# Powered attention: the recurrence's transposes moved to the numerator's and denominator's PSUM banks, its rows to the end of the same round, and layer norm rows to ScalarE

### Which function is being tuned?

```python
def _L1_attn_ref(hidden_states, Wq, Wk, Wv, Wo, gamma, beta):
    ...
    q = (hidden_states @ Wq.T).reshape(b, t, H, D)      # b, t, H, D = 4, 512, 16, 32
    k = (hidden_states @ Wk.T).reshape(b, t, H, D)
    v = (hidden_states @ Wv.T).reshape(b, t, H, D)
    q = _feature_map(q, gamma, beta)                    # layer norm of x * gamma + beta in each head
    k = _feature_map(k, gamma, beta)
    q = q * D ** (-0.5)
    attn = jnp.einsum('bqhd,bkhd->bhqk', q, k) ** 2
    attn = jnp.where(mask, attn, 0.0)                   # causal
    o = jnp.einsum('bhqk,bkhd->bqhd', attn, v)
    z = jnp.sum(attn, axis=-1)
    o = o / (jnp.swapaxes(z, 1, 2)[..., None] + EPS)
    return o.reshape(b, t, H * D) @ Wo.T

def step(carry, kv_t):                                  # _L1_xattn_ref, scanned over 128 positions
    p, q, o = carry
    kt, vt = kv_t
    no = jnp.maximum(o, u + kt)
    A, E = jnp.exp(o - no), jnp.exp(u + kt - no)
    y = (A * p + E * vt) / (A * q + E)
    no2 = jnp.maximum(w + o, kt)
    A2, E2 = jnp.exp(w + o - no2), jnp.exp(kt - no2)
    return ((A2 * p + E2 * vt, A2 * q + E2, no2), y)

def reference(...):
    x = _layernorm(x + _L0_attn_ref(...), axis=-1)
    x = _layernorm(x + _L0_xattn_ref(...), axis=-1)
    x = _layernorm(x + _L0_ffn_ref(...), axis=-1)
    x = _layernorm(x + _L1_attn_ref(x, ...), axis=-1)             # powered attention
    x = _layernorm(x + _L1_xattn_ref(16, 128, 512, w, u, x, ctx_2048), axis=-1)   # the recurrence
    x = _layernorm(x + _L1_ffn_ref(x, W_g, W_u, W_d), axis=-1)    # ternary FFN
    return x
```

### Which lines change?

- `kx` and `zn` transposes of the first three recurrences leave the ring; they alternate between `ps_num` and `ps_den`, waiting for `o_read` or `excess_ready` (the division's reads), and `weighted` waits until the `kx` banks have been read (`bonus_ready`).
- The keys are turned two in head group 0, one in 1, one in 2 (before: one, two, one), and VectorE's scans and fractions follow in a new order.
- `row_back` stands between the value projections at the end of the same round; VectorE's `z_row` and the statistics of that layer norm follow there, and all four quotients end in the same round.
- VectorE divides and splits head group 3 ahead of the last two quotients; TensorE computes the next round's first query columns ahead of `out_proj(t, 3)` (before: behind it).
- The rows of both layer norms in these rounds are made by ScalarE (`x3_row`, `x4_row`) from a shift that VectorE makes; before, VectorE (x3) and GpSimd (x4) made them. GpSimd's `pow` for x4 is now ahead of `lower_keys`.
- Weights K and O are loaded into buffers of their own at once, both folds come before the low parts, and `scales(0)` moves from head group 2 to 1 in the last round.

```diff
--- before.py
+++ after.py
@@ -1211,7 +1211,6 @@
         w_l_at = nc.sbuf_base - 4 * KT * D * 4
         w_h_at = w_l_at - 4 * KT * D * 4
         xs, res = sb("d_xs", [P, TB, D]), sb("d_res", [P, 2, TB, D])
-        w_raw = [res[:, 0], res[:, 1]]
         xT_h, xT_l = sb("d_xT_h", [P, KT, TOK], F32R), sb("d_xT_l", [P, KT, TOK], F32R)
         xT_at = nc.sbuf_base - 2 * KT * TOK * 4
         qk = sb("d_qk", [P, 2, TOK])
@@ -1235,6 +1234,8 @@
         entry, entry_v = sb("d_entry", [P, 2, TB, EXT]), sb("d_entry_v", [P, 2, TB, EXT])
         p_ext, q_ext = sb("d_p_ext", [P, TB, EXT]), sb("d_q_ext", [P, TB, EXT])
         den, den_inv, zT, vT = (sb("d_den", [P, KT, TB, P]), sb("d_den_inv", [P, 2, TB, P]), sb("d_zT", [P, KT, TB, P]), sb("d_vT", [P, KT, TB, P]))
+        w_raw = [res[:, 0], res[:, 1], zT[:].rearrange("p c b q -> p c (b q)"), vT[:].rearrange("p c b q -> p c (b q)")]
+        shift3, shift4 = sb("d_shift3", [P, TB]), sb("d_shift4", [P, TB])
 
         PART = KT * D * 4
 
@@ -1268,9 +1269,9 @@
             w_fold w_high w_split xT_high xT_split v_ready q_ready k_ready sums_read norms_ready vs_ready
             s_done square_ready masked av_done ln_ready inv_ready excess_ready o_read o_ready oT_high oT_split out_done added x3_ready
             keys_ready entry_ready bonus_ready ev_ready p_ready q_scan part_ready num_ready den_ready den_ln den_inv_ready
-            z_part z_ready zn_read x4_ready tail_full""".split()
+            z_part z_ready zn_read x4_ready tail_full side_full shift3_ready shift4_ready""".split()
         S = {n: sem("d_" + n) for n in names}
-        w_loaded = [sem("d_w_loaded0"), sem("d_w_loaded1")]
+        w_loaded = [sem(f"d_w_loaded{c}") for c in range(4)]
         F = {n: sem("f_" + n) for n in """w_signs xn_ready quant cols_ready xq_ready evacuated g_done u_done y_done g_ready silu_ready
             prod_ready prod_high prod_split added out_stored out_ready last_ready shift_ready""".split()}
         raw_loaded, x4_loaded = [sem("f_raw_loaded0"), sem("f_raw_loaded1")], [sem(f"f_x4_loaded{i}") for i in range(4)]
@@ -1279,21 +1280,18 @@
         block = ctx.enter_context(nc.Block())
 
 
-        TURN = ((0,), (1, 2), (3,), ())
+        TURN = ((0, 1), (2,), (3,), ())
         uses = [("xt", 0, kt) for kt in range(KT)] + [("v", 0, i) for i in range(TB)] + [("q", 0, 0), ("k", 0, 0)]
         for t in range(TG):
             for m in range(KT):
-                uses += [("su", t, m)] + ([("q", t, m + 1)] if m < 3 else [])
-                if t >= 2 and m == 0:
-                    uses += [("zn", t - 2, i) for i in range(TB)]
-                if t:
-                    uses += [("kx", t - 1, c) for c in TURN[m]]
-                if m < 3:
-                    uses += [("k", t, m + 1)]
+                uses += [("su", t, m)] + ([("q", t, m + 1), ("k", t, m + 1)] if m < 3 else [])
             if t + 1 < TG:
                 uses += [("xt", t + 1, kt) for kt in range(KT)] + [("q", t + 1, 0), ("k", t + 1, 0)] + [("v", t + 1, i) for i in range(TB)]
         uses += [("ft", 0, k) for k in range(TURNS)]
         place = {use: n for n, use in enumerate(uses)}
+
+        side = [use for r in range(TG - 1) for use in [("kx", r, c) for c in range(KT)] + [("zn", r, i) for i in range(TB) if r + 2 < TG]]
+        side_place = {use: n for n, use in enumerate(side)}
         emptied = {"xt": (S["xT_split"], 4), "v": (S["v_ready"], 4), "q": (S["q_ready"], 4), "k": (S["k_ready"], 4), "su": (S["sums_read"], 4),
                    "kx": (S["bonus_ready"], 4), "zn": (S["zn_read"], 4), "ft": (F["evacuated"], TURNS)}
 
@@ -1307,6 +1305,8 @@
         tail_place = {use: n for n, use in enumerate(tail)}
 
         def bank(*use):
+            if use in side_place:
+                return (ps_num, ps_den)[use[2] % 2]
             return ps_den if use in tail_place else ring[place[use] % 2]
 
         def ps_u(n):
@@ -1314,6 +1314,15 @@
 
         def claim(pe, *use):
 
+            if use in side_place:
+                kind, r, i = use
+                products = (r + 2) * KT if kind == "zn" else (r + 1) * KT + [i in cs for cs in TURN].index(True)
+                pe.wait_ge(S["o_read" if i % 2 == 0 else "excess_ready"], products)
+                if kind == "zn" and i >= 2:
+                    pe.wait_ge(S["zn_read"], r * TB + i - 1)
+                elif kind == "kx" and r and i < 2:
+                    pe.wait_ge(S["zn_read"], r * TB)
+                return
             if use in tail_place:
                 n = tail_place[use]
                 last = tail[n - 1] if n else None
@@ -1327,10 +1336,12 @@
                 pe.wait_ge(S["excess_ready"], TG * KT)
 
         def filled(instruction, *use):
-            instruction.then_inc(S["tail_full"] if use in tail_place else ring_full[place[use] % 2], 1)
+            instruction.then_inc(S["side_full"] if use in side_place else S["tail_full"] if use in tail_place else ring_full[place[use] % 2], 1)
 
         def await_full(eng, *use):
-            if use in tail_place:
+            if use in side_place:
+                eng.wait_ge(S["side_full"], side_place[use] + 1)
+            elif use in tail_place:
                 eng.wait_ge(S["tail_full"], tail_place[use] + 1)
             else:
                 eng.wait_ge(ring_full[place[use] % 2], place[use] // 2 + 1)
@@ -1347,8 +1358,7 @@
             sp.dma_start(wu[:], wu_dram).then_inc(S["small_loaded"], 16)
             sp.dma_start(ramp[:], w_row_dram.rearrange("(a n) -> a n", a=1).broadcast_to([P, D])).then_inc(S["small_loaded"], 16)
             for c in (K, O):
-                sp.wait_ge(S["w_split"], (c - 1) * KT)
-                sp.dma_start(w_raw[c % 2], w_dram[c]).then_inc(w_loaded[c % 2], 16)
+                sp.dma_start(w_raw[c], w_dram[c]).then_inc(w_loaded[c], 16)
             sp.wait_ge(S["w_split"], 4 * KT)
             for t in range(2):
                 sp.dma_start(res[:, t], x2_dram[t]).then_inc(S["res_loaded"], 16)
@@ -1473,14 +1483,12 @@
                     if t > 0:
                         for c in TURN[m]:
                             entry_values(t - 1, c)
-                    if t >= 2 and m == 1:
-                        ln4.power_step(gps, t - 2)
-                        for i in range(TB):
-                            x4_row(t - 2, i)
                     if t == TG - 1 and m == 0:
                         ln_in.power_step(gps, 0)
                 if t < TG - 1:
                     ln3.power_step(gps, t)
+                    if t:
+                        ln4.power_step(gps, t - 1)
                     lower_keys(t)
 
             def low(n):
@@ -1528,9 +1536,9 @@
                 if c in (Q, K):
                     act.wait_ge(S["w_fold"], 2 + 4 * c)
                 else:
-                    act.wait_ge(w_loaded[c % 2], 16 * (c // 2 + 1))
+                    act.wait_ge(w_loaded[c], 16)
                 for kt in range(KT):
-                    act.activation(w_h[:, c, kt], w_raw[c % 2][:, kt], ACT.Copy).then_inc(S["w_high"], 1)
+                    act.activation(w_h[:, c, kt], w_raw[c][:, kt], ACT.Copy).then_inc(S["w_high"], 1)
 
             def values(t, i):
                 await_full(act, "v", t, i)
@@ -1583,11 +1591,19 @@
                 act.wait_ge(S["den_ln"], n)
                 act.activation(den_inv[:, c % 2], den_inv[:, c % 2], ACT.Exp, scale=-1.0).then_inc(S["den_inv_ready"], 1)
 
+            def x3_row(t, i):
+                act.wait_ge(S["shift3_ready"], t + 1)
+                act.activation(res[:, t % 2, i], res[:, t % 2, i], ACT.Identity, bias=shift3[:, i:i + 1], scale=ln3.rstd[:, i:i + 1]).then_inc(S["x3_ready"], 1)
+
+            def x4_row(r, i):
+                act.wait_ge(S["shift4_ready"], r + 1)
+                act.activation(res[:, r % 2, i], res[:, r % 2, i], ACT.Identity, bias=shift4[:, i:i + 1], scale=ln4.rstd[:, i:i + 1]).then_inc(S["x4_ready"], 1)
+
             xT_highs(0, range(KT))
             w_highs(V)
             for i in range(TB):
                 values(0, i)
-                if i in (1, 3):
+                if i in (0, 2):
                     w_highs((Q, K)[i // 2])
             columns("q", 0, 0)
             columns("k", 0, 0)
@@ -1650,6 +1666,9 @@
                             entries(t - 1, c)
                     if m < 3:
                         columns("k", t, m + 1)
+                    if t >= 2 and m < 2:
+                        x4_row(t - 2, 2 * m)
+                        x4_row(t - 2, 2 * m + 1)
                     if recur and m:
                         den_inverse(t - 1, m - 1)
                     if not more and m == 3:
@@ -1669,6 +1688,8 @@
                     columns("k", t + 1, 0)
                     for i in range(TB):
                         values(t + 1, i)
+                    for i in range(TB):
+                        x3_row(t, i)
 
             for n in range(TG * NB):
                 gates(n)
@@ -1700,8 +1721,8 @@
         def _(dve):
             def fold(c):
 
```

(67 more changed lines are left out.)

### What does the profiler show before the change?

How to read it: one execution, slowest core, us unless ns; L and a number is a source line. 1 busy time by engine, 2 the same in 40 slices (tenths; PEclk the granted TensorE clock), 3 DMA queues, 4 the chain that set the end, 5 groups by cost and what they waited for, 6 DMA issues and landing times. The chain is left out here.

```text
span 2318.4 us, 29481 instructions
## 1 busy us (share of the span) xinstructions
PE 2081.7 (90%) x11179; PEld 1652.3 (71%) x11200; DVE 1094.2 (47%) x1861; ACT 819.3 (35%) x1672; POOL 462.8 (20%) x372
## 2 busy tenths in 40 slices
PE   8999999999999996899967999997698878788896
PEld 6888888888888885688756788785576656455454
DVE  2333223333333335766655333222558778778653
ACT  4334333433343333222214322221435334554332
POOL 3001200300030001111011222221123336153332
PEclk9999999999999998999988999999899989899998
DMA  4012002000200003000014221010401011530000
GB/s 182 18 39 87 18 18 90 18 18 18 90 18 18 18 18 125 3 37 36 19 39 147 97 83 55 18 64 28 169 1 37 1 73 44 195 107 19 19 1 37
DMA packets 25920, 123.12 MB, mean 53 GB/s; under 512 B 3632, under 2 KB 3696, under 8 KB 14576
## 3 DMA queue, kind: packets, MB, share of 16 engines
q1 hardware_dynamic: 23408, 113.59, 13.3%
q10 hardware_dynamic: 2432, 8.46, 1.1%
HBM read 107.29 MB, written 14.75 MB: 53 GB/s over the span
## 5 line engine op out<-in xcount | busy, mean ns | idle before, releaser
L60 PE MATMUL a_ring<-a_xT_h,a_w_h 128*128 128x512 f32 x512 | 208.6, 407 | 5.6 <-POOL a_w_l L157 3.0
L249 DVE COPY a_kT<-a_ring 128x512 f32<-128x512 f32 x64 | 44.3, 692 | 332.5 <-PE a_ring L62 315.3
L62 PE MATMUL a_ring<-a_xT_h,a_w_l 128*128 128x512 f32 x512 | 200.4, 391 | 0.0
L61 PE MATMUL a_ring<-a_xT_l,a_w_h 128*128 128x512 f32 x512 | 199.9, 390 | 0.0
L157 POOL TENSOR_TENSOR a_w_l<-a_w_raw,a_w_h 128x512 fp32r<-128x512 f32 x64 | 80.5, 1299 | 596.0 <-ACT a_w_h L163 595.9
L1082 DVE TENSOR_TENSOR c_act_m<-c_act_f,c_mask_rows 128x512 f32<-128x512 f32 x64 | 44.3, 691 | 225.7 <-ACT c_act_f L971 219.2
L914 POOL TENSOR_TENSOR c_act_l<-c_act_m,c_act_h 128x512 fp32r<-128x512 f32 x64 | 82.7, 1292 | 293.7 <-ACT c_act_h L973 293.7
L1488 POOL TENSOR_TENSOR d_oT_l<-d_inv_o,d_oT_h 128x512 fp32r<-128x512 f32 x64 | 86.1, 1347 | 198.5 <-ACT d_oT_h L1628 198.5
L192 ACT ACTIVATE a_probs<-a_ps_s,a_negmax 128x128 f32<-128x128 f32 x256 | 90.7, 366 | 94.4 <-DVE a_negmax L256 94.4
L2183 PE MATMUL d_ps_s<-f_down,d_oT_h 128*128 128x512 f32 x256 | 112.7, 440 | 11.8 <-POOL d_oT_l L1488 9.2
L207 ACT ACTIVATE a_v<-a_ring 128x512 f32<-128x512 f32 x64 | 38.0, 597 | 219.0 <-PE a_ring L62 216.5
(11 more groups left out here) (357 smaller groups left out, 5255.8 us busy)
## 6 DMA issues: line engine op xcount, KB each, us to landing
a_xT_raw<-in_xT_dram SPq DMA_DIRECT2D x16, 1024.0 KB, 4.8
a_w_raw<-in_w_attn_dram SPq DMA_DIRECT2D x12, 1024.0 KB, 10.4
f_raw<-in_w_ternary_dram SPq DMA_DIRECT2D x12, 1024.0 KB, 4.9
c_res<-in_w_ffn_dram SPq DMA_DIRECT2D x32, 256.0 KB, 3.2
c_mask_rows<-c_mask_dram ACTq DMA_DIRECT2D x16, 512.0 KB, 3.6
a_w_raw<-in_w_attn_dram SPq DMA_DIRECT2D x16, 256.0 KB, 6.4
acc<-in_x_dram SPq DMA_DIRECT2D x1, 4096.0 KB, 21.7
b_c_raw<-in_ctxT_dram SPq DMA_DIRECT2D x4, 1024.0 KB, 6.1
```

The costliest lines, as they stand in the source:

```text
L60: nc.tensor.matmul(out, st_h, mv_h, start=first, stop=False)
L61: nc.tensor.matmul(out, st_h, mv_l, start=False, stop=False)
L62: return nc.tensor.matmul(out, st_l, mv_h, start=False, stop=last)
L249: dve.tensor_copy(kT[:, j % 2], ring[2 * (j % 2) + 1][:]).then_inc(k_ready, 1)
```

### How fast was the old version?

| | |
|---|---|
| median of 3 runs | 2318.83 us |
| profiled execution, its time | 2320.07 us |
| its span in the profile | 2318.4 us |
| mean granted TensorE clock | 0.96 |
| TensorE matmul busy | 2081.7 us (90%) |
| VectorE busy | 1094.2 us (47%) |
| ScalarE busy | 819.3 us (35%) |
| GpSimd busy | 462.8 us (20%) |
| the four rounds of powered attention | about 1670 to 2000 us of the span |

### Did it help?

The edit saved 0.56% of the run time.

The changed kernel took 2307.82 us, the median of 6 runs (2303.32 to 2310.23), beside 2318.95 us for the kernel before (6 runs, 2317.04 to 2321.56). The ratio is 0.9944, 95% interval 0.993 to 0.9957: some 11 us faster.

A forecast was written before the change was run, and what follows sets the result against it. TensorE was taken to set the pace of the four rounds whenever its inputs came in time. The terms -15 - 4 - 3 - 6 + 10 gave -18 us, near 2301; forecast 2300 us, range 2284 to 2316.

The forecast's parts named there:

- the order at the round's end: At the round ends, TensorE's 19.5 us wait for head group 3's low part was to shrink by 15 us.
- the clock: A higher granted clock in TensorE's shorter gaps could give a few us more, outside the sum.
- the quotients' move: No term in the sum; only in the slower case did moved quotients and rows half eat the round-end gain.
- The late keys: In two rounds keys wait behind the last turned row, x4 statistics, pow and additions: 5 us new TensorE wait each, 10 in all.
- The freed ring banks: Transposes leave the ring, so TensorE's 9.5 us wait behind the key norms was to shrink, counted as 4 us.
- VectorE's relief: VectorE loses x3 rows, and x4 rows and statistics in head group 0, where it was taken as full: 6 us over three rounds.
- earlier scales: In the last round, the 5.8 us wait before the quantised turns was to shrink by 3 us as scales come earlier.
- The weights: The new order of loading the weights was counted as nothing.
- The strongest way to the other side: Late keys hold up the following round, VectorE stays full, 10 us become 25, round-end gain half eaten: about 2325 us; slower 0.06.

### Why was the prediction right, and which of its steps were not?

The prediction was 2300 us, with 2284 to 2316 as range; measured were 2307.82 us against 2318.95. The direction and the main mechanism were right. The sum (-18 us) was too large by 7. That it missed by no more is in part luck: a loss of 10 to 14 us was not seen, and 5 us of gain at the round's end and 2 us at the keys were on the other side.

**Main cause of the gain: the order at the round's end.** Before, TensorE waited 19.5 us in four rounds for VectorE's low part of the last head group (2.0, 7.1, 7.0 and 3.4 us). In the last three rounds two quotients stood in front of it on VectorE; in the first three TensorE had no independent work between the two last projections. The prediction said this would go, and took 15 us for it. In the changed kernel the wait is 0.2 us. With that order alone in the kernel before, the kernel took 2298.28 us against 2319.37: 21 us faster (ratio 0.9898, 0.9882 to 0.9915). With that order undone in the changed kernel it took 2327.73 us, about 19.5 us more than the changed one. So the order is worth 20 us and is more than the whole gain; the rest of the change costs 8 to 10 us. How the 20 us divide between VectorE's order and TensorE's was not measured. The prediction's 15 us were too small: it kept back 4.5 us of the wait as if it would remain, and it left the clock out of the sum. The clock gave something in one round: in the stretch with the round 1 wait the mean granted clock was 0.88 in the kernel before and 1.00 in the kernel with the new order alone, where that round was 10.3 us shorter for 7.1 us of wait. In round 2 it was 9.1 us for 7.0, with other waits 2.2 us shorter and the same busy time, and in round 3 the 3.4 us came back as other waits for VectorE.

**The step that failed: the quotients' move was taken as free.** The change moves VectorE's quotient 0 from head group 2 to the end of head group 3. The prediction's sum has no term for it (it names moved quotients only in its way to 2325 us, as something that eats the gain at the round's end), and it expected the quantised turns of the last round to come 3 us earlier. But the inverse that ScalarE makes for column group 2 reuses quotient 0's buffer and has to wait for it, and on ScalarE the inverse stands ahead of the attention's own inverse and of the evacuation of the quantised turns. ScalarE stood idle for it 23.4 us in three rounds; TensorE's waits at the quantised turns were 12.6 us (9.5 for ScalarE, 2.1 for the quantised rows, 1.0 for the norms) where they had been 9.8 (1.2, 5.8 and 2.8). With quotient 0 back in head group 2 they were 6.7 us, close to the 3 us less of the prediction, and the kernel took 2293.85 us, some 14 us less than the changed kernel (10 us between the stages of the profiled executions). This is the largest loss: round 3 took 91.3 us before, 95.6 us in the changed kernel and 90.1 us with the quotient back. The Trainium skill's page "PSUM — Partial Sum Buffer", section "Engine vs sequencer instructions", says that ScalarE's queue is strict FIFO; this trace agrees: both of the evacuations' banks were full from 1960.8 us on, yet nothing ran on ScalarE for 8.17 us ahead of the inverse at 1968.4 us, and the evacuation began right behind it.

**The late keys were foreseen, and about the right size.** The prediction gave 5 us in each of two rounds for keys that wait for the last turned row, the second layer norm's statistics and its pow. Measured were 6.8 us each, and 2.6 us in a third round, where the keys wait for ScalarE: its x3 rows stand behind the last value's evacuation, and GpSimd idled 10.1 us for them. With the shift and the keys moved ahead, the wait fell from 16.1 to 4.8 us, 3.5 us came back as waits for the division, and the kernel took 2299.92 us, some 8 us less than the changed kernel (6 us between the stages of the profiled executions), beside the 10 us predicted.

**The freed ring banks.** The recurrence's transposes left the two shared banks, and the 9.5 us that they had waited there behind the key norms were predicted to shrink by 4. In the trace they are gone, and 4.0 us of waits for the division's reads took their place, so these waits became 5.5 us less. No run isolates what that is worth.

**VectorE's relief, 6 us predicted.** It rested on a wrong reading: the prediction has VectorE full in head group 0 of the later rounds, as in its 19.65 of 20 us of the last round, but in the first 15 us of rounds 2 and 3 VectorE was busy 11.6 us in the kernel before, and the x4 rows that it takes off VectorE there were GpSimd's; VectorE had the subtraction of the turned rows and the statistics. VectorE's busy time in the whole kernel fell only from 1094.2 to 1087.4 us, and in round 3 from 76.9 of 91.3 us to 74.5 of 95.6. The runs do not isolate what that is worth: the rest of the change without the order costs 8.4 us net, and it contains the two losses of some 14 and 8 us that the runs removed one at a time. By subtraction some 14 us of gain would stand against them (10 us by the stages of the profiled executions), for banks, relief, earlier scales and weights together, if the effects simply added; a kernel with both mended was not run, so that is an estimate. The prediction had 13 us for the first three.

**The weights, counted as nothing,** gave next to nothing. From the stage's first transpose to its first scores it took 37.1 us before, 34.4 after and 35.2 to 35.5 in the three variants of the changed kernel. But round 0 gave it back: with it the two stretches took 108.1 us with the order alone, 106.9 in the changed kernel and 107.7 and 107.9 in the two variants that keep its order, and 110.2 with the order undone against 110.3 before; TensorE was busy 69.3 us in round 0 of the changed kernel at a mean granted clock of 0.95, and 66.5 us at 1.00 with the order alone, for 632 matmuls each.

The strongest way to the other side was named as 2325 us, with late keys and full VectorE. The changed kernel with the old order at the round's end came to 2327.73 us: that outcome would have needed the order's gain to fail, and it did not.

### What carries over to other kernels?

When the busiest engine waits at a stage's end, look at what stands in front of the awaited result on the other engine's queue, and at what independent work could fill the wait; here that order alone was worth 20 us, and the change of buffers, banks and engines around it cost 8 to 10. Before an operation is moved later, list everything that waits for it, reuse of a double buffer included, and what stands behind each waiter on its in-order engine. A result that several engines pass along (shift, row, key) should be started ahead of work that is not on its chain.

### What did the runs show of the hardware?

A VectorE scan of 128x516 took 1.22 us with GpSimd idle (at 1952.2 us in the changed kernel) and up to 2.21 us beside GpSimd. Timeline of the kernel before, VectorE and then GpSimd:

```profile
1947.78 2.21 DVE L1787 TENSOR_TENSOR_SCAN d_q_ext<-d_decay,d_entry 128x516 f32<-128x516 f32 x1
...
1953.78 1.22 DVE L1787 TENSOR_TENSOR_SCAN d_q_ext<-d_decay,d_entry 128x516 f32<-128x516 f32 x1
1954.92 1.57 DVE L1791 TENSOR_TENSOR_SCAN d_p_ext<-d_decay,d_entry_v 128x516 f32<-128x516 f32 x1
```

```profile
1947.28 3.70 POOL L1453 TENSOR_TENSOR d_entry_v<-d_entry,d_vT 128x512 f32<-128x512 f32 x2
1950.94 1.93 POOL L413 TENSOR_TENSOR d_ln_rstd<-d_ln_var_eps,d_ln_power 128x4 f32<-128x4 f32 x1
1952.97 11.29 POOL L417 TENSOR_SCALAR d_res<-d_res,d_ln_moments,d_ln_rstd 128x512 f32<-128x512 f32 x4
```

The slow scan overlaps GpSimd's multiplication of two tiles. The other two overlap GpSimd's rows of the layer norm, which have one large input and took 2.8 us each there: the first kept its 1.22 us, the second took 1.57 (a scan of that line took 1.20 us at 1970.0 us). The Trainium skill's page "SBUF — State Buffer", section "Who interferes with whom", says that a VectorE instruction with two SBUF inputs contends with a GpSimd instruction that reads SBUF; the slow scan agrees with it. GpSimd's rows also read SBUF and cost the first scan nothing, and the trace does not show which of the two stood back. The same rows took 0.73 us each on ScalarE (2.93 us for four) in the changed kernel.

In one stretch the mean granted clock was 0.88 with 6.0 us of TensorE idle in 27.4 us, and 1.00 with none, in nearly the same work, and there the removed wait was worth more than its own length (10.3 us for 7.1 in that round). One round later it was not: TensorE's busy time was 76.9 us before and 76.6 after, at 0.93 and 0.94.
